# Two graph networks in one kernel: the residual's x by its own DMA, x loaded a pass ahead, x statistics in three pieces

## The chip, the cores and the metric

The kernel runs on one core of a Trainium2 chip. The metric is device time in microseconds, the median over runs. A core has a matrix engine (TensorE, PE in the rows; its weight loads are PEld), a vector engine (VectorE, DVE), a scalar engine (ScalarE, ACT), a general-purpose engine (GpSimd, POOL) and a queue engine that issues the DMAs here (SyncE, SP). Each runs its own list of instructions in order, and they wait for each other by semaphores.

## The reference, cut to what matters

There are 64 blocks of 128 nodes with 384 features each. Two networks of two layers run one after the other, each on the normalised input, and the input is added to the result:

```
h = maximum(layernorm(x), 0)
x = x + network_one(h, adj)
h = maximum(layernorm(x), 0)
x = x + network_two(h, adj)

# a layer of network one
u    = h @ h.T / sqrt(384)
d    = softmax(u) * adj
attn = d / (sum(d) + 1e-10)
ctx  = (attn * upper) @ (h @ wl.T + bl) + diag(attn) * (h @ ws.T + bs) + (attn * lower) @ (h @ wr.T + br)
h    = relu(layernorm(ctx) * g + beta)
```

A layer of network two masks two score matrices, `h @ (h @ Wleft.T).T` and the same with `Wright`, takes exp, multiplies by adj, divides by the row's sum, applies it to `h @ Wlin.T + b`, and normalises and rectifies in the same way. The x that is added at the end of each network is that network's unnormalised input.

## The kernel before, in words

Two blocks make a group (G = 2), and two groups run interleaved as streams 0 and 1. A pass takes one group of each stream through both layers, so a pass has four steps: step k = 0 and 1 are layer one of stream 0 and 1, step 2 and 3 are layer two of them. There are 16 passes in each network. The loop is written over k = 1, 2, 3, 4, where 4 is step 0 of the next pass. On every engine the order of the work is the order in which the code is written; nothing is scheduled.

Every matrix product is made in three passes of float32r (high x high, low x high, high x low; lines 67, 72, 77), so each operand has a high part, a rounded copy made by ScalarE, and a low part, the rest.

In a step of network one TensorE runs the six projections of the group (line 343, into three banks), the transpose of the masked attention, the transposes of the next step's normalised input (line 320), the context products, and last the scores of the next step (line 332). VectorE adds the biases (`proj_bias`, line 711: six a step, in the order left and right of block 0, left and right of block 1, self of both), takes the row maximum (685), multiplies exp by adj (`n_delta`, 697), masks the transposed attention (719), takes its diagonal (704) and low part (724), takes the low part of the next step's input (`hT_low`, 674 for layer one, 678 for layer two), and sums and measures the context (648, 652, 658). ScalarE makes the high parts (451, 495), exp (465), the normalisations (410, 419), and for layer two three ReLUs with scale and shift (431) and the high half of their result (438). GpSimd subtracts the low parts of the projections (534, four a step), does the powers (539, 546) and the scaling and shifting of the finished output (559, 566).

The x statistics are for the next pass's input of a stream: `x_stats_of` does two bn_stats (631), two aggregations (634) and adds epsilon (636), all in one place, in steps 1 and 2, behind the third bias and ahead of the fourth. GpSimd turns the variance into 1/sigma (`x_power`, 539) at the end of its part of that step; VectorE makes the shift behind `hT_low` (`x_shift_of`, 624); ScalarE normalises in the step after it (410).

The residual (665 in network one, 1300 in two) adds x from the tile `x_res`, a copy that ScalarE made of `x_in` (`keep_x`, 447 and 1091), so that `x_in` comes free for the next load. There is one `x_in`, `x_res`, `x_out` and `adj_in` per stream. SyncE's queue is one list: in network one the two x loads of the next pass are issued at the head of a pass, behind the store of stream 1 of the pass before, when the input is normalised and its copy made; then the loads of adj and the stores of x1, the network's result in HBM.

Of the kernel before, what the change touches and what calls it, by code (L numbers as in the profile page):

```python
# [10 lines left out]
G = 2  # L11
STREAMS = 2
# [5 lines left out]
PRE_EPS = 1e-5  # L18
# [104 lines left out]
def network_one(nc, shared, x, adj, weights, rows, columns, consts, x1):  # L123
# [10 lines left out]
    with ExitStack() as ctx:  # L134
# [81 lines left out]
        x_rstd_ready, x_shift_ready, x_res_ready = sem("x_rstd_ready"), sem("x_shift_ready"), sem("x_res_ready")  # L216
# [11 lines left out]
        def _(sp):  # L228
            def load_x(i, s, source=x_g):
                sp.dma_start(x_in[s][:], source[bass.ds(i * STREAMS + s, 1)].rearrange("a p b d -> (a p) b d")  # L230
                             ).then_inc(x_loaded[s], 16)

# [30 lines left out]
            for s in range(STREAMS):  # L263
                sp.sem_inc(x1_stored[s], 16)

            with sp.Fori(0, iters - 1) as it:

                a_normed, a_kept, b_normed, b_kept, a_adj_used, a_summed, b_adj_used, b_summed = (
                    sp.to_reg(v) for v in (
                        after(it, 0, 1, 1), after_group(it, 0, 1, 1),  # L270
                        after(it, 1, 1, 1), after_group(it, 1, 1, 1),
                        after(it, 2, G, G), after_group(it, 0, G, G),
                        after(it, 3, G, G), after_group(it, 1, G, G)))
                sp.wait_ge(o_ready, a_normed)
                sp.wait_ge(x_res_ready, a_kept)
                load_x(it + 1, 0)
                sp.wait_ge(o_ready, b_normed)
                sp.wait_ge(x_res_ready, b_kept)
                load_x(it + 1, 1)
                sp.wait_ge(delta_done, a_adj_used)  # L280
                load_adj(it + 1, 0)
                sp.wait_ge(x1_ready, a_summed)
                store_x1(it, 0)
                sp.wait_ge(delta_done, b_adj_used)
                load_adj(it + 1, 1)
                sp.wait_ge(x1_ready, b_summed)
                store_x1(it, 1)

            last = iters - 1
            for s in range(STREAMS):  # L290
                sp.wait_ge(x1_stored[s], 32)
                sp.wait_ge(o_ready, after(last, s, 1, 1))
                sp.wait_ge(x_res_ready, after_group(last, s, 1, 1))
                load_x(0, s, x1_g)
# [109 lines left out]
        def _(act):  # L404
# [39 lines left out]
            def keep_x(it, s):  # L444

                act.wait_ge(x_loaded[s % STREAMS], loads_until(it, s))
                act.activation(x_res[s % STREAMS][:], x_in[s % STREAMS][:], ACT.Copy).then_inc(x_res_ready, 1)

# [29 lines left out]
            def step(it, k, first=False, final=False, split=()):  # L478
# [24 lines left out]
                if k == 4:  # L503
# [951 lines left out]
```

## Time and profile before

| | |
|---|---|
| median of 3 runs | 1809.91 us (1808.45 to 1810.18) |
| the profiled execution, its own time | 1804.54 us |
| its span in the profile | 1802.8 us |
| TensorE busy | 1756.2 us, 97% |
| VectorE busy | 1448.8 us, 80% |
| ScalarE busy | 1076.6 us, 60% |
| GpSimd busy | 770.6 us, 43% |
| DMA engines, mean over the span | 38 GB/s, 68.79 MB in all |
| TensorE's granted clock | 0.996 of full speed |

The durations that the argument uses come from the profiled execution, which took 5.4 us less than the median of the runs. The profile's span begins with the first instruction and ends with the last. Network one fills the first half of it, to about 900 us, and network two the rest. Matmuls are pipelined and their ends are modelled, so the starts are the surer reading.

### The profile page before, as it was taken

The numbers are of one execution on the slowest core, as the hardware profiler recorded it, in microseconds if no ns is written. First come the engines' busy times: TensorE is split into PE (matmuls) and PEld (weight loads), VectorE is DVE, ScalarE is ACT, GpSimd is POOL, SyncE is SP. The second block draws the span as 40 slices with busy tenths as digits, with TensorE's granted clock in tenths as the row PEclk, the third lists the DMA queues.
The fourth block names the chain that finished last, engine by engine and source line by source line (L and its number), as shares of the span: only waits on it lengthen the run. The fifth ranks groups of instructions, "written<-read, shape, count | busy, mean of one in ns | idle before, by whom it ended". The sixth has DMA issues, their size and how long they took to land. (4 is left out here: it accounts for less than half of the span.)

```text
span 1802.8 us, 37733 instructions
## 1 busy us (share of the span) xinstructions
PE 1756.2 (97%) x11840; PEld 1713.9 (95%) x11840; DVE 1448.8 (80%) x3907; ACT 1076.6 (60%) x2222; POOL 770.6 (43%) x959
## 2 busy tenths in 40 slices
PE   7999999999999999999899999999999999999996
PEld 6999999999999999999799999999999999999996
DVE  6888888888888888888767777777877777777875
ACT  5565556566556555555656566666666665666664
POOL 4655566555666555666732222122212222221222
PEclk9999999999999999999999999999999999999998
DMA  5000111010111001110221011110011110111100
GB/s 180 26 30 29 41 38 41 15 40 29 41 38 40 15 29 41 41 38 18 77 73 42 9 41 32 41 41 28 21 32 41 41 41 9 41 32 41 41 18 18
DMA packets 55991, 68.79 MB, mean 38 GB/s; under 512 B 3616, under 2 KB 54304, under 8 KB 55968
## 3 DMA queue, kind: packets, MB, share of 16 engines
q1 hardware_dynamic: 55968, 68.51, 11.7%
q8 instruction: 12, 0.20, 0.0%
q14 instruction: 11, 0.09, 0.0%
HBM read 43.33 MB, written 25.17 MB: 38 GB/s over the span
## 5 line engine op out<-in xcount | busy, mean ns | idle before, releaser
L534 POOL TENSOR_TENSOR n_proj_lo<-n_proj,n_proj_hi 128x384 fp32r<-128x384 f32 x256 | 261.0, 1022 | 113.8 <-ACT n_proj_hi L451 113.1
L67 PE MATMUL n_ps_w<-n_w_hi,hT_halves 128*128 128x384 f32 x1152 | 272.2, 344 | 1.1 <-ACT n_ident_r L517 1.1
L77 PE MATMUL n_ps_w<-n_w_lo,hT_halves 128*128 128x384 f32 x1152 | 262.8, 335 | 0.0
L72 PE MATMUL n_ps_w<-n_w_hi,hT_halves 128*128 128x384 f32 x1152 | 262.7, 335 | 0.0
L451 ACT ACTIVATE n_proj_hi<-n_proj 128x384 fp32r<-128x384 f32 x256 | 133.1, 520 | 165.0 <-DVE n_proj L711 165.0
L1176 POOL TENSOR_TENSOR n_c_sigma<-n_c_var,n_half 128x2 f32<-128x2 f32 x64 | 44.6, 696 | 427.5 <-DVE n_c_var L1283 427.5
L72 PEld LDWEIGHTS n_ps_w<-n_w_hi,hT_halves 128*128 128x128 f32 x1152 | 206.3, 188 | 0.0
L77 PEld LDWEIGHTS n_ps_w<-n_w_lo,hT_halves 128*128 128x128 f32 x1152 | 206.0, 188 | 0.0
L67 PEld LDWEIGHTS n_ps_w<-n_w_hi,hT_halves 128*128 128x128 f32 x1152 | 195.2, 190 | 1.4 <-ACT n_ident_r L517 1.4
L711 DVE TENSOR_TENSOR n_proj<-n_ps_w,row 128x384 f32<-128x384 f32 x256 | 142.1, 555 | 49.4 <-PE n_ps_w L77 48.3
L1330 DVE TENSOR_TENSOR n_wh_lo<-n_ps_wh,n_wh_hi 128x512 fp32r<-128x512 f32 x192 | 132.9, 692 | 43.5 <-ACT n_wh_hi L1096 43.5
L1096 ACT ACTIVATE n_wh_hi<-n_ps_wh 128x512 fp32r<-128x512 f32 x192 | 113.6, 592 | 87.8 <-PE n_ps_wh L77 87.0
L442 ACT ACTIVATE n_u_cross<-n_ps_u 128x256 fp32r<-128x256 f32 x64 | 24.6, 384 | 151.4 <-PE n_ps_u L332 151.4
L1001 PE MATMUL n_ps_u<-n_wh_hi,hT_halves 128*128 128x256 f32 x384 | 113.1, 294 | 0.1
L1063 ACT ACTIVATE ctx_o<-ctx_o,n_c_shift,n_c_rstd 128x384 f32<-128x384 f32 x128 | 83.8, 702 | 44.4 <-DVE n_c_shift L1240 43.2
L1002 PE MATMUL n_ps_u<-n_wh_hi,hT_halves 128*128 128x256 f32 x384 | 108.0, 281 | 0.0
L1003 PE MATMUL n_ps_u<-n_wh_lo,hT_halves 128*128 128x256 f32 x384 | 107.6, 280 | 0.0
L544 POOL TENSOR_TENSOR n_c_var<-n_c_mv,n_eps_den 128x2 f32<-128x2 f32 x64 | 17.2, 269 | 205.8 <-DVE n_c_mv L658 205.8
L77 PE MATMUL n_ps_wh<-hT_halves,n_second_hi 128*128 128x256 f32 x576 | 102.6, 287 | 0.0
L72 PE MATMUL n_ps_wh<-hT_halves,next_lo 128*128 128x256 f32 x576 | 100.9, 284 | 0.0
L67 PE MATMUL n_ps_wh<-hT_halves,next_hi 128*128 128x256 f32 x576 | 100.8, 284 | 0.0
L77 PE MATMUL n_ps_wh<-hT_halves,next_hi 128*128 128x256 f32 x576 | 100.6, 284 | 0.0
(147 smaller groups left out, 4904.9 us busy)
## 6 DMA issues: line engine op xcount, KB each, us to landing
x_in<-x SPq DMA_DIRECT2D x64, 384.0 KB, 3.3
x<-x_out SPq DMA_DIRECT2D x32, 384.0 KB, 2.8
out<-x_out SPq DMA_DIRECT2D x32, 384.0 KB, 2.5
adj_in<-adj SPq DMA_DIRECT2D x64, 128.0 KB, 2.7
n_w_raw<-weights SPq DMA_DIRECT2D x9, 576.0 KB, 6.7
row<-rows SPq DMA_DIRECT2D x12, 192.0 KB, 8.6
w_raw<-weights SPq DMA_DIRECT2D x3, 576.0 KB, 8.5
const<-consts SPq DMA_DIRECT2D x1, 320.0 KB, 3.5
```

Of the source, the lines that this page charges most:

```text
L67: pe.matmul(out, a_hi, b_hi, start=(i == 0), stop=False)
L72: pe.matmul(out, a_lo, b_hi, start=False, stop=False)
L77: last = pe.matmul(out, a_hi, b_lo, start=False, stop=(i == len(pairs) - 1))
L451: act.activation(proj_hi[:, b, m], proj[:, b, m], ACT.Copy).then_inc(proj_hi_ready, 1)
L534: pool.tensor_tensor(proj_lo[:, b, m], proj[:, b, m], proj_hi[:, b, m].bitcast(F32), ALU.subtract).then_inc(proj_lo_ready, 1)
L711: dve.tensor_tensor(out, ps_w[:, n % 3, 0:D], row[:, ROW_BIAS + (k % STEPS // STREAMS) * 3 + m, :], ALU.add).then_inc(proj_out, 1)
L1001: pe.matmul(ps_u[:, b], h_hi, f_hi, start=(kt == 0), stop=False)
L1002: pe.matmul(ps_u[:, b], h_lo, f_hi, start=False, stop=False)
L1003: last = pe.matmul(ps_u[:, b], h_hi, f_lo, start=False, stop=(kt == KT - 1))
L1063: last = act.activation(ctx_o[s][:, b, :], ctx_o[s][:, b, :], ACT.Identity, bias=c_shift[:, b:b + 1], scale=c_rstd[:, b:b + 1])
L1096: act.activation(wh_hi[:, ht], ps_wh[:, n % 2], ACT.Copy).then_inc(wh_hi_ready, 1)
L1330: dve.tensor_tensor(wh_lo[:, ht], ps_wh[:, n % 2], wh_hi[:, ht].bitcast(F32), ALU.subtract).then_inc(wh_lo_ready, 1)
```

## The change

Four things are done. First, `keep_x` and its copy on ScalarE are gone from both networks; `x_res` is now loaded from HBM by a DMA of its own, `load_res`, behind the store that frees it, and the residual waits for that load. Second, in network one the x load of a stream is issued as soon as its `x_in` has been normalised, two passes ahead in the numbering (`it + 2`), from inside the pass (`turn`), ahead of that stream's store. Third, the x statistics of network one are cut in three: the first bn_stats behind the row maximum, the second ahead of `hT_low`, the aggregation and the variance around the context's mean. Fourth, the power on GpSimd and the shift on VectorE move into the step after, the power between GpSimd's second and third subtraction, the shift behind the attention's diagonal.

```diff
--- before.py
+++ after.py
...
+            def load_res(i, s):
+                sp.dma_start(x_res[s][:], x_g[bass.ds(i * STREAMS + s, 1)].rearrange("a p b d -> (a p) b d")
+                             ).then_inc(res_loaded[s], 16)
-
-            with sp.Fori(0, iters - 1) as it:
-
-                a_normed, a_kept, b_normed, b_kept, a_adj_used, a_summed, b_adj_used, b_summed = (
+                load_res(0, s)
+
+            def turn(it, load_next):
+                a_adj_used, a_normed, a_summed, b_adj_used, b_normed, b_summed = (
                     sp.to_reg(v) for v in (
-                        after(it, 0, 1, 1), after_group(it, 0, 1, 1),
-                        after(it, 1, 1, 1), after_group(it, 1, 1, 1),
-                        after(it, 2, G, G), after_group(it, 0, G, G),
-                        after(it, 3, G, G), after_group(it, 1, G, G)))
-                sp.wait_ge(o_ready, a_normed)
-                sp.wait_ge(x_res_ready, a_kept)
-                load_x(it + 1, 0)
-                sp.wait_ge(o_ready, b_normed)
-                sp.wait_ge(x_res_ready, b_kept)
-                load_x(it + 1, 1)
+                        after(it, 2, G, G), after(it, 4, 1, 1), after_group(it, 0, G, G),
+                        after(it, 3, G, G), after(it, 5, 1, 1), after_group(it, 1, G, G)))
                 sp.wait_ge(delta_done, a_adj_used)
                 load_adj(it + 1, 0)
+                sp.wait_ge(o_ready, a_normed)
+                load_next(0)
                 sp.wait_ge(x1_ready, a_summed)
                 store_x1(it, 0)
+                load_res(it + 1, 0)
                 sp.wait_ge(delta_done, b_adj_used)
                 load_adj(it + 1, 1)
+                sp.wait_ge(o_ready, b_normed)
+                load_next(1)
                 sp.wait_ge(x1_ready, b_summed)
                 store_x1(it, 1)
-
+                load_res(it + 1, 1)
+
+            for s in range(STREAMS):
+                sp.wait_ge(o_ready, after(0, s, 1, 1))
+                load_x(1, s)
+            with sp.Fori(0, iters - 2) as it:
+                turn(it, lambda s: load_x(it + 2, s))
             last = iters - 1
             for s in range(STREAMS):
                 sp.wait_ge(x1_stored[s], 32)
-                sp.wait_ge(o_ready, after(last, s, 1, 1))
-                sp.wait_ge(x_res_ready, after_group(last, s, 1, 1))
-                load_x(0, s, x1_g)
+            turn(last - 1, lambda s: load_x(0, s, x1_g))
             for i in range(6, 9):
                 load_weights(i)
             sp.wait_ge(delta_done, after(last, 2, G, G))
...
-
-            def keep_x(it, s):
-
-                act.wait_ge(x_loaded[s % STREAMS], loads_until(it, s))
-                act.activation(x_res[s % STREAMS][:], x_in[s % STREAMS][:], ACT.Copy).then_inc(x_res_ready, 1)
...
-                if k == 4:
-                    act.wait_ge(x1_ready, after_group(it, 0, G, G))
-                    keep_x(it, 2)
                 if not last:
                     copy_cross(it, k + 1)
-                if k == 4:
-                    act.wait_ge(x1_ready, after_group(it, 1, G, G))
-                    keep_x(it, 3)
...
             copy_cross(0, 0)
-            keep_x(0, 0)
             step(0, 0, first=True, split=(5,))
-            keep_x(0, 1)
...
             def step(it, k, split=(), first=False):
                 proj_low(it, k, 0, LEFT)
                 proj_low(it, k, 0, RIGHT)
+                if k in (2, 3):
+                    x_power(it, k)
...
-                if k in (1, 2):
-                    x_power(it, k + 1)
                 if k in (3, 4):
                     res_scale(it, k - 1)
                     res_shift(it, k - 1)
...
-            def x_stats_of(it, s):
+            def x_stats_of(it, s, b):
                 t = s % STREAMS
                 dve.wait_ge(x_loaded[t], loads_until(it, s))
-                for b in range(G):
-                    dve.bn_stats(x_stats[:, b, :], x_in[t][:, b, :]).then_inc(x_stats_done, 1)
+                dve.bn_stats(x_stats[:, b, :], x_in[t][:, b, :]).then_inc(x_stats_done, 1)
+
+            def x_mean_of(it, s):
+                t = s % STREAMS
                 carried_wait(x_stats_done, after_group(it, s, G, G))
                 for b in range(G):
                     dve.bn_aggr(x_mv[t][:, b, :], x_stats[:, b, :]).then_inc(x_mv_done, 1)
+
+            def x_var_of(it, s):
                 dve.wait_ge(x_mv_done, after_group(it, s, G, G))
-                dve.tensor_scalar(x_var[:], x_mv[t][:, :, 1], PRE_EPS, None, ALU.add).then_inc(x_var_ready, 1)
+                dve.tensor_scalar(x_var[:], x_mv[s % STREAMS][:, :, 1], PRE_EPS, None, ALU.add).then_inc(x_var_ready, 1)
...
                 s = k % STREAMS
-                dve.wait_ge(x_res_ready, after_group(it, s, 1, 1))
+                dve.wait_ge(res_loaded[s], loads_until(it, s))
...
             def step(it, k):
                 proj_bias(it, k, 0)
                 score_max(it, k)
+                if k in (1, 2):
+                    x_stats_of(it, k + 1, 0)
                 proj_bias(it, k, 1)
                 attention(it, k)
                 proj_bias(it, k, 2)
-                if k in (1, 2):
-                    x_stats_of(it, k + 1)
                 proj_bias(it, k, 3)
                 mask_attn(it, k)
                 attn_diagonal(it, k)
+                if k in (2, 3):
+                    x_shift_of(it, k)
                 attn_low(it, k)
                 proj_bias(it, k, 4)
                 if (k + 1) % STEPS < STREAMS:
@@ -741,14 +740,18 @@
                     proj_bias(it, k, 5)
                 else:
                     proj_bias(it, k, 5)
+                    if k in (1, 2):
+                        x_stats_of(it, k + 1, 1)
                     hT_low(it, k + 1)
-                if k in (1, 2):
-                    x_shift_of(it, k + 1)
                 context_sum(it, k, 0)
                 if k in (3, 4):
                     residual(it, k - 1, 0)
                 context_sum(it, k, 1)
+                if k in (1, 2):
+                    x_mean_of(it, k + 1)
                 context_mean(it, k)
+                if k in (1, 2):
+                    x_var_of(it, k + 1)
                 if k in (3, 4):
                     residual(it, k - 1, 1)
...
             for s in range(STREAMS):
                 sp.sem_inc(x_loaded[s], 16)
                 sp.sem_inc(adj_loaded[s], 16)
+            load_res(0, 0)
             sp.wait_ge(last_summed, G)
+            load_res(0, 1)
             sp.dma_start(x_g[x_g.shape[0] - 1], x_out[1][:]).then_inc(shared.x1_stored[1], 16)
             for s in range(STREAMS):
                 sp.wait_ge(shared.x1_stored[s], 16 * (iters + 1))
@@ -913,25 +929,25 @@
 
             with sp.Fori(0, iters - 1) as it:
 
-                a_normed, a_kept, a_adj_used, b_normed, b_kept, b_adj_used, a_summed, b_summed = (
+                a_normed, a_adj_used, b_normed, b_adj_used, a_summed, b_summed = (
                     sp.to_reg(v) for v in (
-                        after(it, 0, 1, 1), after_group(it, 0, 1, 1), after_group(it, 0, 2, 2),
-                        after(it, 1, 1, 1), after_group(it, 1, 1, 1), after_group(it, 1, 2, 2),
+                        after(it, 0, 1, 1), after_group(it, 0, 2, 2),
+                        after(it, 1, 1, 1), after_group(it, 1, 2, 2),
                         after_group(it, 0, G, G), after_group(it, 1, G, G)))
                 sp.wait_ge(o_ready, a_normed)
-                sp.wait_ge(x_res_ready, a_kept)
                 load_x(it + 1, 0)
                 sp.wait_ge(sides_done, a_adj_used)
                 load_adj(it + 1, 0)
                 sp.wait_ge(o_ready, b_normed)
-                sp.wait_ge(x_res_ready, b_kept)
                 load_x(it + 1, 1)
                 sp.wait_ge(sides_done, b_adj_used)
                 load_adj(it + 1, 1)
                 sp.wait_ge(sum_ready, a_summed)
                 store_out(it, 0)
+                load_res(it + 1, 0)
                 sp.wait_ge(sum_ready, b_summed)
                 store_out(it, 1)
+                load_res(it + 1, 1)
...
-                if k == 3 and not final:
-                    act.wait_ge(sum_ready, after_group(it, 0, G, G))
-                    keep_x(it, 2)
-                if k == 4:
-                    act.wait_ge(sum_ready, after_group(it, 1, G, G))
-                    keep_x(it, 3)
...
             linear_high(0, 0, 0)
-            keep_x(0, 0)
-            act.wait_ge(last_summed, G)
-            keep_x(0, 1)
             step(0, 0)
...
```

How VectorE's list changes in step 1 of network one, between the row maximum and the attention's mask; the projections' biases are `n_proj`. Before:

```order
L688 TENSOR_SCALAR n_exp_bias<-n_row_max 128x2
...
L711 TENSOR_TENSOR n_proj<-n_ps_w,row 128x384
...
L697 ISA n_delta,n_d_sum<-n_prob,adj_in 128x128
...
L711 TENSOR_TENSOR n_proj<-n_ps_w,row 128x384
...
L631 BN_STATS n_x_stats<-x_in 128x6 x2
...
L634 BN_AGGR n_x_mv<-n_x_stats 128x2 x2
L636 TENSOR_SCALAR n_x_var<-n_x_mv 128x2
...
L711 TENSOR_TENSOR n_proj<-n_ps_w,row 128x384
L719 TENSOR_TENSOR n_aT<-n_ps_ctx,const 128x512
```

And now, in the same place:

```order
L685 TENSOR_SCALAR n_exp_bias<-n_row_max 128x2
...
L623 BN_STATS n_x_stats<-x_in 128x6
...
L708 TENSOR_TENSOR n_proj<-n_ps_w,row 128x384
...
L694 ISA n_delta,n_d_sum<-n_prob,adj_in 128x128
...
L708 TENSOR_TENSOR n_proj<-n_ps_w,row 128x384
...
L716 TENSOR_TENSOR n_aT<-n_ps_ctx,const 128x512
```

One bn_stats stands ahead of the second bias, and nothing of the statistics is left ahead of the fourth.

The end of the same step on VectorE, from the two self projections (`n_own`) to the context's mean. Before:

```order
L711 TENSOR_TENSOR n_own<-n_ps_w,row 128x384
...
L678 TENSOR_TENSOR hT_halves<-n_hT,hT_halves 128x6x128
...
L624 SCALAR_TENSOR_TENSOR n_x_shift<-n_x_mv,n_x_rstd 128x2
...
L648 SCALAR_TENSOR_TENSOR ctx_o<-n_own,n_diag,n_ps_ctx 128x384
L652 BN_STATS n_c_stats<-ctx_o 128x6
...
L658 BN_AGGR n_c_mv<-n_c_stats 128x2 x2
```

And now:

```order
L708 TENSOR_TENSOR n_own<-n_ps_w,row 128x384
L623 BN_STATS n_x_stats<-x_in 128x6
...
L675 TENSOR_TENSOR hT_halves<-n_hT,hT_halves 128x6x128
...
L645 SCALAR_TENSOR_TENSOR ctx_o<-n_own,n_diag,n_ps_ctx 128x384
L649 BN_STATS n_c_stats<-ctx_o 128x6
...
L629 BN_AGGR n_x_mv<-n_x_stats 128x2 x2
L655 BN_AGGR n_c_mv<-n_c_stats 128x2 x2
L633 TENSOR_SCALAR n_x_var<-n_x_mv 128x2
```

The second bn_stats stands directly ahead of `hT_low`, and the shift behind it is gone to the next step.

GpSimd's list in step 2, behind the small operations of the context's normalisation, as it is now:

```order
L527 TENSOR_TENSOR n_proj_lo<-n_proj,n_proj_hi 128x384
...
L527 TENSOR_TENSOR n_proj_lo<-n_proj,n_proj_hi 128x384
L531 ISA
L532 TENSOR_TENSOR n_x_rstd<-n_x_var,minus_half 128x2
...
L527 TENSOR_TENSOR n_proj_lo<-n_proj,n_proj_hi 128x384
...
L527 TENSOR_TENSOR n_proj_lo<-n_proj,n_proj_hi 128x384
```

Before, the power for the same stream stood behind the four subtractions of the step ahead of this one.

## Rows read from the trace of the kernel before

**Rows 1.** Stretches inside each network: us, busy us per engine, granted clock, DMA share, GB/s.

```profile
core 0: us, PE busy (x) PEld busy (x) DVE busy (x) ACT busy (x) POOL busy (x), PEclk, DMA share, GB/s
100.00:700.00 600.00, 591.74 (x3593) 578.53 (x3592) 509.69 (x1403) 351.19 (x835) 362.31 (x462) 1.00 0.11 34
1000.00:1700.00 700.00, 699.90 (x5227) 685.15 (x5226) 551.44 (x1475) 434.74 (x785) 173.79 (x205) 1.00 0.10 32
```

**Rows 2.** Timeline, TensorE, the scores that begin steps 0, 1, 2, 3, 0, 0.

```profile
70.57 0.88 PE L332 MATMUL n_ps_u<-hT_halves 128*128 128x256 f32 x6
83.89 0.88 PE L332 MATMUL n_ps_u<-hT_halves 128*128 128x256 f32 x6
98.42 0.95 PE L332 MATMUL n_ps_u<-hT_halves 128*128 128x256 f32 x6 [0.48 <-DVE hT_halves L678]
111.82 0.95 PE L332 MATMUL n_ps_u<-hT_halves 128*128 128x256 f32 x6
125.21 0.88 PE L332 MATMUL n_ps_u<-hT_halves 128*128 128x256 f32 x6
...
838.21 0.88 PE L332 MATMUL n_ps_u<-hT_halves 128*128 128x256 f32 x6
```

**Rows 3.** The list of waits: us in total, times, longest us.

```profile
DVE n_x_stats L631 <- DMA x_in<-x: 9.9, 15, 3.9
...
PE n_ps_u L332 <- DVE hT_halves L678: 8.0, 17, 0.5
PE n_ps_oT L945 <- PEq L134: 7.8, 1, 7.8
```

**Rows 4.** Timeline, VectorE and ScalarE in step 1: start, duration, idle before.

```profile
91.57 1.02 DVE L631 BATCH_NORM_STATS2 n_x_stats<-x_in 128x6 f32<-128x384 f32 x2 [0.18 <-DMA x_in<-x]
...
93.12 0.56 DVE L711 TENSOR_TENSOR n_proj<-n_ps_w,row 128x384 f32<-128x384 f32 x1
...
94.85 1.46 ACT L431 ACTIVATE n_hT<-n_ps_oT,col 128x256 f32<-128x256 f32 x3
...
96.35 0.85 ACT L438 ACTIVATE hT_halves<-n_hT 128x768 fp32r<-128x768 f32 x1
...
97.32 0.96 DVE L678 TENSOR_TENSOR hT_halves<-n_hT,hT_halves 128x768 fp32r<-128x768 f32 x1 [0.51 <-ACT hT_halves L438]
```

**Rows 5.** Timeline, VectorE in steps 2 (first three) and 3.

```profile
102.78 0.56 DVE L711 TENSOR_TENSOR n_proj<-n_ps_w,row 128x384 f32<-128x384 f32 x1 [0.60 <-PE n_ps_w L77]
...
109.91 0.56 DVE L711 TENSOR_TENSOR n_own<-n_ps_w,row 128x384 f32<-128x384 f32 x1 [0.17 <-PE n_ps_w L77]
...
110.71 0.96 DVE L678 TENSOR_TENSOR hT_halves<-n_hT,hT_halves 128x768 fp32r<-128x768 f32 x1 [0.24 <-ACT hT_halves L438]
...
119.28 0.56 DVE L711 TENSOR_TENSOR n_proj<-n_ps_w,row 128x384 f32<-128x384 f32 x1 [1.00 <-PE n_ps_w L77]
```

**Rows 6.** Timeline, the x load's issue and its first reader, one later pass.

```profile
143.12 0.99 SPq L230 DMA_DIRECT2D x_in<-x  x2
...
147.12 0.56 DVE L631 BATCH_NORM_STATS2 n_x_stats<-x_in 128x6 f32<-128x384 f32 x1 [1.11 <-DMA x_in<-x]
```

**Rows 7.** Timeline, GpSimd and mask products in step 1, step 2, step 1.

```profile
88.70 2.07 POOL L534 TENSOR_TENSOR n_proj_lo<-n_proj,n_proj_hi 128x384 fp32r<-128x384 f32 x2
...
89.79 1.12 DVE L697 CUSTOM_DVE_ANT_0 n_delta<-n_prob,adj_in 128x128 f32<-128x128 f32 x1
...
103.87 0.28 DVE L697 CUSTOM_DVE_ANT_0 n_delta<-n_prob,adj_in 128x128 f32<-128x128 f32 x1
...
103.98 1.05 POOL L534 TENSOR_TENSOR n_proj_lo<-n_proj,n_proj_hi 128x384 fp32r<-128x384 f32 x1 [0.19 <-ACT n_proj_hi L451]
...
95.29 1.15 POOL L539 TENSOR_TENSOR n_x_rstd<-n_x_var,minus_half 128x2 f32<-128x2 f32 x1
```

**Rows 8.** ScalarE's copy in network one: count, ns shortest/median/longest.

```profile
L447 ACT ACTIVATE x_res<-x_in x32: 832/838/853, 14.4 to 854.8; 128x768 f32<-128x768 f32 x32
```

**Rows 9.** Timeline, network two: an x load's issue and its reader.

```profile
1038.10 0.39 SPq L892 DMA_DIRECT2D x_in<-x  x1
...
1049.68 1.02 DVE L1247 BATCH_NORM_STATS2 n_x_stats<-x_in 128x6 f32<-128x384 f32 x2
```

More of the change, by code:

```diff
@@ L215, in network_one @@
         x_stats_done, x_mv_done, x_var_ready = sem("x_stats_done"), sem("x_mv_done"), sem("x_var_ready")
-        x_rstd_ready, x_shift_ready, x_res_ready = sem("x_rstd_ready"), sem("x_shift_ready"), sem("x_res_ready")
+        x_rstd_ready, x_shift_ready = sem("x_rstd_ready"), sem("x_shift_ready")
+        res_loaded = [sem(f"res_loaded{s}") for s in range(STREAMS)]
         scaled_ready, shifted_done, x1_ready = sem("scaled_ready"), sem("shifted_done"), sem("x1_ready")
@@ L761, in _ @@
             dve.sem_inc(proj_out, 3)
-            x_stats_of(0, 0)
+            for b in range(G):
+                x_stats_of(0, 0, b)
+            x_mean_of(0, 0)
+            x_var_of(0, 0)
             x_shift_of(0, 0)
@@ L767, in _ @@
             weights_low(2)
-            x_stats_of(0, 1)
+            for b in range(G):
+                x_stats_of(0, 1, b)
+            x_mean_of(0, 1)
+            x_var_of(0, 1)
             x_shift_of(0, 1)
@@ L879, in network_two @@
         x_stats_done, x_mv_done, x_var_ready = sem("x_stats_done"), sem("x_mv_done"), sem("x_var_ready")
-        x_rstd_ready, x_shift_ready, x_res_ready = sem("x_rstd_ready"), sem("x_shift_ready"), sem("x_res_ready")
+        x_rstd_ready, x_shift_ready = sem("x_rstd_ready"), sem("x_shift_ready")
+        res_loaded = [sem(f"res_loaded{s}") for s in range(STREAMS)]
         scaled_ready, shifted_done, sum_ready = sem("scaled_ready"), sem("shifted_done"), sem("sum_ready")
@@ L893, in load_x, with load_res @@
                              ).then_inc(x_loaded[s], 16)
+            def load_res(i, s):
+                sp.dma_start(x_res[s][:], x_g[bass.ds(i * STREAMS + s, 1)].rearrange("a p b d -> (a p) b d")
+                             ).then_inc(res_loaded[s], 16)
             def load_adj(i, s):
@@ L1086, in copy_adjT @@
                                ACT.Copy).then_inc(adjT_ready, 1)
-            def keep_x(it, s):
-                act.wait_ge(x_loaded[s % STREAMS], loads_until(it, s))
-                act.activation(x_res[s % STREAMS][:], x_in[s % STREAMS][:], ACT.Copy).then_inc(x_res_ready, 1)
             def factor_high(it, k, ht):
@@ L1296, in residual @@
                 s = k % STREAMS
-                dve.wait_ge(x_res_ready, after_group(it, s, 1, 1))
+                dve.wait_ge(res_loaded[s], loads_until(it, s))
                 for b in range(G):
```

## The prediction, made before the changed kernel ran

> **What bounds the kernel now.** I read the busy time by stretches first. TensorE is busy for 699.90 of 700 us in network two, and for 591.74 of 600 us in network one [rows 1]. Network two therefore has nothing to win: whatever leaves ScalarE there leaves an engine that TensorE never waits for. All that the change can give lies in network one, where TensorE loses about 1.4%.
>
> Where it loses them is read from the starts of the score matmuls, one group in every step [rows 2]. I count a step from its scores to the next. Steps 0, 1, 2 and 3 of one block pair take 13.32, 14.53, 13.40 and 13.39 us (83.89 - 70.57, and so on). Fourteen whole passes from 70.57 to 838.21 take 767.64 us, 54.83 each, so an average step 1 takes 54.83 - 13.32 - 13.40 - 13.39 = 14.72 us: 1.40 more than step 0, which does the same matmuls. That is where the loss lies.
>
> What step 1 waits for is in the list of waits [rows 3]: the scores wait for hT_low (line 678), 17 times, 0.5 at most. The wait is the end of a chain that is late for 5 us before it. The timeline of step 1 shows this chain [rows 4], with the times counted from the step's scores at 83.89: the x statistics start at 7.68, held 0.18 by the DMA of x; the fourth projection's bias can only follow at 9.23; then ScalarE's three ReLUs at 10.96, the high half at 12.46, hT_low at 13.43, and 1.10 later the next scores, at 14.53. In step 3, which has no x statistics, the same bias runs at 7.46 (119.28 - 111.82), there as soon as TensorE has the projection ready [rows 5]. So 1.77 us of lateness stem from the statistics and from the x that lands late for them.
>
> **The change part by part.** *The statistics, first cut.* One bn_stats takes 0.56, and two back to back 1.02 [rows 4, 6], so one costs the next instruction about 0.47. Before, two of them, two aggregations and the variance stood ahead of the fourth bias in steps 1 and 2. Now only one stands early, ahead of the second bias. In step 2 there is free time for it, since that bias waits 0.60 for TensorE (102.78 in [rows 5]); in step 1 VectorE is later (it has just done the residual) and the mask products (line 697) move back by up to 0.47. Before, the second of these was held to 1.12 by GpSimd, whose two operations ran without a gap from 88.70 to 90.77 [rows 7]. GpSimd's second one needs the bias that now also comes 0.47 later, so I expect the order of step 2, where the product slips in ahead (103.87, 0.28 long, against GpSimd's 103.98). That would finish the products near 6.2 instead of 7.0. Should it stay behind, they finish near 7.1, and the fourth bias at 7.46 is hardly touched. So this piece costs 0, with a bound of 0.3 a step above. GpSimd's power (1.15, the last row of [rows 7]) moves between the second and third subtraction of the step that follows. It starts today as soon as the last subtraction ends, 2.17 behind the fourth bias's start (95.29 - 93.12). With that bias at 7.46 the last subtraction ends near 9.6, or 10.8 if the power pushes it by its whole length, and the next scores come at 13.4: 0.
>
> *The statistics, second and third cut.* With the fourth bias at 7.46, the ReLUs and the high half all come 1.77 earlier: the high half ends at 13.31 - 1.77 = 11.54, and hT_low could start at 11.65. But the second bn_stats now stands directly ahead of it, behind the sixth bias. In step 2 this bias starts at 11.49 (109.91 - 98.42), held by TensorE [rows 5]; in step 1 it can start 0.07 earlier, as scores that were not delayed take 0.88 and not 0.95 [rows 2]. Bias and bn_stats cost 0.47 each, so hT_low starts at 11.42 + 0.94 = 12.36 in step 1 and at 11.49 + 0.94 = 12.43 in step 2. From hT_low to the scores it takes 1.10 and 1.11 (14.53 - 13.43; 13.40 - 12.29) [rows 2, 4, 5]. Step 1 becomes 13.46 us, and step 2 becomes 13.54, 0.14 longer than now: ScalarE's lateness there is replaced by a bn_stats in the way. Aggregation and variance go to the end of the step, ahead of the next step's first bias. With their own waits they take 93.12 - 91.57 - 0.94 = 0.61 today [rows 4]; with the early bn_stats that makes 1.08 ahead of a second bias that has 0.60 to spare in step 2, so it is at most 0.48 late there, which is what step 1 bears anyhow: 0. The x shift stands behind the fourth bias, one small operation, with 0.7 us to spare before the high half is wanted (12.36 - 11.65): 0.
>
> *The order of loads.* x is now loaded a pass ahead, from step 2, and not after the store of step 0's residual. In the worst pass now it is issued at 143.12 and read at 147.12, with VectorE waiting 1.11 for it [rows 6]. All x waits together are 9.9 us, 3.9 of them the first load [rows 3], so 6.0 us over fourteen steps. They are inside the 14.72 and must not be counted twice. The new load has more than two steps, so this wait goes.
>
> *The residual's x by DMA.* 32 copies of 0.84 us per network leave ScalarE [rows 8]. Step 1's chain runs over VectorE up to its ReLUs, so I take 0 for them there as well; all of them together are 32 x 0.84 = 27 us of an engine that is busy 351 us of 600 [rows 1]. In exchange 64 loads of 384 KB are added, queued behind the stores. The DMA engines are busy 11% of the time in either network [rows 1]; a load has almost a whole pass of 54.8 us until its residual, so nothing waits: 0. In network two the x load now stands behind one more load of its queue, about 0.5 us of issue; before, x was issued at 1038.10 and read at 1049.68 [rows 9], 11.6 us later, so this is covered also.
>
> *Ends.* The hand-over between the networks idles TensorE for 7.8 us [rows 3]. Its chain runs over GpSimd, which gets a power of 1.15 in its way and the last weights' high halves some 1 us earlier: I take 0, bounds 1.2 either way. Start and tail keep their chains: 0.
>
> *Sum.* Steps 1 and 2 go from 14.72 + 13.40 = 28.12 to 13.46 + 13.54 = 27.00: 1.12 us a pass, times 16 passes, is 17.9 us. From the profiled execution's 1804.54 us (span 1802.8 and 1.7 around it) this makes 1786.6. The median of the runs shown, 1809.91, stands 5.4 above that execution, so the forecast for a median is 1792.0.
>
> **The rivals.** *More is won.* If the bn_stats ahead of hT_low hides in some wait, steps 1 to 3 all come down to 13.32, and 54.83 - 53.28 = 1.55 a pass, 24.8 in all, give 1785.1. Against it: VectorE is in order, and the sixth bias is bound to TensorE.
>
> *Less is won.* The early bn_stats in step 1 and the power in step 2 push the mask products or the fourth bias behind one more GpSimd operation, and hT_low comes 0.3 later in both steps: 16 x (1.12 - 0.60) = 8.3, and 1801.6. For it: a product is held to 1.12 today.
>
> *The lateness only changes its owner.* The step's length is set by something the statistics do not touch, and step 1 stays near 14.7: no change, 1809.9. Against it: steps with and without statistics differ by just this amount [rows 2].
>
> *Slower.* hT_low reads two SBUF tensors, as the mask product does, which took 1.12 beside GpSimd and 0.28 without it [rows 7]. If a GpSimd subtraction, pushed back by the moved power, comes to lie on hT_low in steps 1 and 2, each hold costs up to 1.02: 16 x (2 x 1.02 - 1.12) = 14.7 slower, 1824.6. It decides from a hold of 0.56 a step. Against it: the last subtraction ends by 10.8 as worked out above, 1.6 us before hT_low starts. The Trainium skill, SBUF — State Buffer, section "SBUF: two separate sides", has the rule for it: a VectorE operation with two SBUF inputs and a GpSimd operation take one port pair in turn, each for its whole length. By that rule this rival comes whenever the two overlap; the trace agrees for the mask product.
>
> **How the numbers follow.** Forecast 0.62 (its own range 1788 to 1796), more 0.08, less 0.16, no change 0.08, slower 0.06. The range runs from "more" to "less", 1785 to 1801.5, which holds 0.86 of them. A change of 0.2%, 3.6 us, is about what a measurement of this kernel can tell; so faster 0.86, the same 0.08, slower 0.06.
>
> **What would show it.** Right: score to score, step 1 near 13.46 and step 2 near 13.54, step 0 unchanged; no wait of the statistics for x but the first; the fourth bias near 7.46 in step 1; hT_low starting right behind a bn_stats, and the scores still waiting for hT_low by some 0.1 to 0.2; network two at 55.2 us a pass as now. Wrong: a mask product of 1.1 us in step 2, an hT_low longer than 0.96, a bias that waits behind bn_stats while TensorE is ready, a residual that waits for its load, or gaps of TensorE in network two.

## The result and the profile after

The changed kernel takes 1786.36 us (median of 4 runs, 1785.98 to 1786.71); the kernel before, measured beside it, takes 1810.05 us (4 runs, 1808.45 to 1811.6). The ratio is 0.9872, 95% interval 0.9861 to 0.9884: 23.7 us less, where 17.9 were forecast. The profiled execution of the changed kernel took 1786.28 us (span 1784.5). Between the two profiled executions the gain is 1804.54 - 1786.28 = 18.3 us, so the forecast of the profile (1786.6) held, and the rest of the gain is in what separated the median of before from its profile.

The stretches inside the two networks, as [rows 1] has them of before (us, busy time of each engine, granted clock, DMA share, GB/s):

```profile
core 0: us, PE busy (x) PEld busy (x) DVE busy (x) ACT busy (x) POOL busy (x), PEclk, DMA share, GB/s
100.00:700.00 600.00, 600.00 (x3669) 592.95 (x3668) 509.76 (x1432) 344.17 (x834) 357.88 (x470) 1.00 0.16 48
1000.00:1700.00 700.00, 699.94 (x5232) 685.32 (x5231) 550.19 (x1471) 417.36 (x762) 171.92 (x202) 1.00 0.15 49
```

Network one has filled up from 591.74 to 600.00 us of TensorE in 600, and network two stands where it stood. The starts of the scores, which answer to [rows 2]; the scores are now line 338, and 70.03 begins step 0:

```profile
70.03 0.88 PE L338 MATMUL n_ps_u<-hT_halves 128*128 128x256 f32 x6
83.34 0.88 PE L338 MATMUL n_ps_u<-hT_halves 128*128 128x256 f32 x6
96.77 0.95 PE L338 MATMUL n_ps_u<-hT_halves 128*128 128x256 f32 x6
110.30 0.95 PE L338 MATMUL n_ps_u<-hT_halves 128*128 128x256 f32 x6
123.69 0.88 PE L338 MATMUL n_ps_u<-hT_halves 128*128 128x256 f32 x6
```

The steps take 13.31, 13.43, 13.53 and 13.39 us, the pass 53.66. All fourteen passes take 53.66 or 53.67; before, they took 54.46 to 55.54. The waits, against [rows 3]:

```profile
DVE n_x_stats L623 <- DMA x_in<-x: 3.9, 1, 3.9
PE n_ps_u L338 <- DVE hT_halves L671: 2.0, 1, 2.0
```

Only the first load of x is still waited for, and the scores' 17 waits for the later hT_low are gone from the list; what is left is the one at the start of the program, which the kernel before has too (line 671 is hT_low of layer one, line 675 of layer two). Step 1 on VectorE, ScalarE and GpSimd, against [rows 4, 7]; its scores start at 83.34:

```profile
87.79 0.56 DVE L623 BATCH_NORM_STATS2 n_x_stats<-x_in 128x6 f32<-128x384 f32 x1
...
88.73 0.65 DVE L694 CUSTOM_DVE_ANT_0 n_delta<-n_prob,adj_in 128x128 f32<-128x128 f32 x1
...
89.31 0.28 DVE L694 CUSTOM_DVE_ANT_0 n_delta<-n_prob,adj_in 128x128 f32<-128x128 f32 x1
...
89.53 0.55 DVE L708 TENSOR_TENSOR n_proj<-n_ps_w,row 128x384 f32<-128x384 f32 x1
90.73 0.56 DVE L708 TENSOR_TENSOR n_proj<-n_ps_w,row 128x384 f32<-128x384 f32 x1 [0.66 <-PE n_ps_w L77]
...
92.46 1.46 ACT L437 ACTIVATE n_hT<-n_ps_oT,col 128x256 f32<-128x256 f32 x3
93.95 0.85 ACT L444 ACTIVATE hT_halves<-n_hT 128x768 fp32r<-128x768 f32 x1
...
91.06 2.04 POOL L527 TENSOR_TENSOR n_proj_lo<-n_proj,n_proj_hi 128x384 fp32r<-128x384 f32 x2 [0.58 <-ACT n_proj_hi L452]
...
94.73 0.56 DVE L708 TENSOR_TENSOR n_own<-n_ps_w,row 128x384 f32<-128x384 f32 x1 [0.63 <-PE n_ps_w L77]
95.21 0.55 DVE L623 BATCH_NORM_STATS2 n_x_stats<-x_in 128x6 f32<-128x384 f32 x1
95.67 0.94 DVE L675 TENSOR_TENSOR hT_halves<-n_hT,hT_halves 128x768 fp32r<-128x768 f32 x1
```

Counted from the scores: the first bn_stats at 4.45, the third bias at 6.19, the fourth at 7.39 (9.23 before), the ReLUs at 9.12 (10.96), the high half at 10.61 (12.46), hT_low at 12.33 (13.43), right behind a bn_stats. ScalarE is done with the high half at 11.46, so it no longer sets hT_low: the sixth bias at 11.39, for which VectorE waits 0.63 us on TensorE, and the bn_stats behind it do. So it is in step 2, whose scores start at 96.77:

```profile
109.21 0.94 DVE L675 TENSOR_TENSOR hT_halves<-n_hT,hT_halves 128x768 fp32r<-128x768 f32 x1
```

This is 12.44 behind the scores, again right behind a bn_stats.

### The profile page after: what moved, and what is told of

Read it like the earlier page. It is cut to its first block and busy times, and to the rows that moved or that the text cites. A ratio compares the mean times of both kernels' runs of the same rounds, so it can differ in the third digit from the quotient of the medians.

```text
span 1784.5 us, 37687 instructions
## 1 busy us (share of the span) xinstructions
PE 1749.5 (98%) x11840; PEld 1717.1 (96%) x11840; DVE 1435.3 (80%) x3907; ACT 1028.8 (58%) x2158; POOL 758.1 (42%) x959
```

## The experiments

Ten more executions were profiled: eight of other kernels, in the table, and two of the kernel before. The pass is the mean of fourteen, from the first scores of step 0 to the scores fourteen passes later, divided by 14. The ratio and its 95% interval are against the kernel before as measured beside each: 1810.05 for the changed kernel, 1810.21 for the four below it, 1809.23 for the last four. Those three medians of one kernel differ by 1.0 us, so a gap of 1 us between two rows of different groups says nothing.

| kernel | us | ratio to before | 14 passes of scores | a pass |
|---|---|---|---|---|
| before (profile shown) | 1810.05 | 1 | 70.57 to 838.21 | 54.83 |
| changed | 1786.36 | 0.9872 [0.9861, 0.9884] | 70.03 to 821.36 | 53.67 |
| loads only | 1798.59 | 0.9935 [0.9921, 0.9948] | 70.66 to 832.22 | 54.40 |
| cut only | 1872.11 | 1.0338 [1.0323, 1.0354] | 70.08 to 904.23 | 59.58 |
| cut and loads, ScalarE's copy | 1786.22 | 0.9867 [0.9852, 0.9882] | 69.14 to 820.48 | 53.67 |
| bn_stats ahead of the bias | 1779.12 | 0.9825 [0.9811, 0.9838] | 69.77 to 814.95 | 53.23 |
| both ahead of hT_low | 1800.96 | 0.9953 [0.9936, 0.997] | 71.04 to 835.39 | 54.60 |
| first bn_stats later | 1786.46 | 0.9873 [0.9856, 0.9889] | 70.81 to 822.53 | 53.69 |
| GpSimd on hT_low | 1805.49 | 0.9981 [0.9972, 0.9991] | 71.69 to 839.50 | 54.84 |
| GpSimd before hT_low | 1786.37 | 0.9874 [0.9857, 0.989] | 70.13 to 821.44 | 53.67 |

**Loads alone.** The changed kernel's loads and residual DMA, with the statistics, the power and the shift in their old places:

```
-                sp.wait_ge(o_ready, a_normed)
-                sp.wait_ge(x_res_ready, a_kept)
-                load_x(it + 1, 0)
...
+                sp.wait_ge(o_ready, a_normed)
+                load_next(0)
                 sp.wait_ge(x1_ready, a_summed)
                 store_x1(it, 0)
+                load_res(it + 1, 0)
```

> The changed kernel's loads and residual DMA in both networks; x statistics, GpSimd power and x shift stay in one piece where they stood before the change. Both theories: VectorE waits for x once, at the first load (3.9 us in all, 9.9 before). The statistics of step 1 then start when VectorE comes to them, 0.18 earlier than in the step shown and earlier still in the passes where x was late, so the mean step 1 goes from 14.72 us to about 14.3; steps 0, 2 and 3 stay at 13.32, 13.40 and 13.39. 0.42 us a pass, about 7 us: a profiled execution near 1797.5 against 1804.5. Theory A (x lands at a different time in every execution, and the profiled execution of the kernel before was one with little lateness, which is why its timed runs stand 5.4 us above it): with no wait for x left the timed runs agree with the profiled execution, median near 1797.5, 12 us faster than before. Rival B (the 5.4 us come from something that the change's loads do not touch): the timed runs stand 5 us above their profiled execution again, near 1802.5, 7 us faster.

Step 1 takes 14.25 to 14.37 us in every pass. The list of waits of this kernel:

```profile
PE n_ps_u L338 <- DVE hT_halves L671: 7.8, 17, 0.5
...
DVE n_x_stats L624 <- DMA x_in<-x: 4.0, 1, 4.0
```

The scores still wait 17 times, 0.5 us at most, for hT_low, while x is never late: the lateness of x and the place of the statistics are two causes. The profiled execution took 1797.99 us and the median is 1798.59, so nothing like 5.4 us stands between them any more. The loads are worth 11.6 us of median, and theory A (the 5.4 us were waits for x that landed later) has its first support.

**The kernel before, twice more.** Unchanged, to read its waits in other executions.

> The kernel before, unchanged, profiled once more, on another day of its life. Theory A (the executions of the kernel before differ by how late x lands): this execution's own time less its statistics' waits for x beyond the first load is the same as in the profile shown, 1804.5 - 6.0 = 1798.5 us, within 1 us; if it takes about 1810 us, as its timed runs did, its waits for x come to 15 us in all, 11 of them beyond the first. Rival B (something else makes that difference): the waits for x stay near 6 us beyond the first while the time is near 1810 us.

> The kernel before, unchanged, profiled a third time. As for the second: by theory A its own time less the waits for x beyond the first load is 1798.5 us within 1; by rival B the waits do not follow the time.

They took 1810.72 and 1809.26 us. The waits for x, first of the second profile, then of the third:

```profile
DVE n_x_stats L631 <- DMA x_in<-x: 15.8, 16, 3.8
```

```profile
DVE n_x_stats L631 <- DMA x_in<-x: 14.1, 15, 3.9
```

Less the waits beyond the first load, the three executions take 1804.54 - 6.0 = 1798.5, 1810.72 - 12.0 = 1798.7 and 1809.26 - 10.2 = 1799.1 us: the same within 0.6, and the loads-only kernel's time. Theory A holds. The profile that the prediction worked from was the odd one: the 28 other executions of this kernel on record took 1807.08 us or more. The timeline of the second profile, step 1 with its scores at 84.39, shows what differs:

```profile
89.01 1.00 SPq L230 DMA_DIRECT2D x_in<-x  x2
...
92.71 1.02 DVE L631 BATCH_NORM_STATS2 n_x_stats<-x_in 128x6 f32<-128x384 f32 x2 [0.82 <-DMA x_in<-x]
```

The load is issued 4.62 behind the scores; in the profile of the prediction this was 4.57 to 4.63 in all fourteen passes. There the statistics could start 7.49 to 8.61 behind the scores, here 7.91 to 8.77. The issue is equally early, and the same transfer lands later. Why it does in one execution and not in another stays open (the second and third ran on one chip; on which the first ran is not on record).

**The cut alone.** Statistics, power and shift as in the changed kernel; loads and copy as before.

```
+                if k in (1, 2):
+                    x_stats_of(it, k + 1, 0)
                 proj_bias(it, k, 1)
                 attention(it, k)
                 proj_bias(it, k, 2)
-                if k in (1, 2):
-                    x_stats_of(it, k + 1)
...
+                    if k in (1, 2):
+                        x_stats_of(it, k + 1, 1)
                     hT_low(it, k + 1)
```

> The x statistics cut in three pieces with GpSimd's power and the x shift moved as in the changed kernel; loads and ScalarE's copy of x as before the change. My theory (the early cut needs x a pass ahead): x of step 2 lands between 7.6 and 8.6 us behind the scores of step 1, but the first bn_stats now asks for it at 4.4, ahead of the second bias on the same engine. VectorE waits some 3.5 us there, the products and the fourth bias go to 11 or later instead of 9.23, so step 1 becomes 16.5 to 18 us in place of 14.72, and the kernel is slower, 1840 to 1860 us. Rival (the cut alone is what helps, and x could come when it likes): step 1 near 13.5 us, kernel near 1790 us.

It is 3.4% slower, more than I expected: step 1 takes 18.7 to 20.1 us, the others are as in the changed kernel. VectorE in step 1, scores at 83.39, and TensorE in the same step:

```profile
91.79 0.56 DVE L630 BATCH_NORM_STATS2 n_x_stats<-x_in 128x6 f32<-128x384 f32 x1 [3.88 <-DMA x_in<-x]
```

```profile
90.06 0.69 PE L77 MATMUL n_ps_w<-n_w_lo,hT_halves 128*128 128x384 f32 x3
93.35 0.43 PE L360 MATMUL n_ps_ctx<-const,n_delta 128*128 128x128 f32 x2 [2.61 <-DVE n_d_sum L701]
94.61 1.02 PE L320 MATMUL n_ps_oT<-const,ctx_o 128*128 128x128 f32 x6 [0.82 <-ACT ctx_o L419]
...
96.39 1.16 PE L72 MATMUL n_ps_w<-n_w_hi,hT_halves 128*128 128x384 f32 x3
97.35 1.16 PE L77 MATMUL n_ps_w<-n_w_lo,hT_halves 128*128 128x384 f32 x3
...
98.98 0.68 PE L72 MATMUL n_ps_w<-n_w_hi,hT_halves 128*128 128x384 f32 x3
```

VectorE's wait of 3.88 us is the one expected. What I had left out stands on TensorE: after idling 2.61 and 0.82 us it does three matmuls of the same shape in 1.16 us and not 0.68. They start 0.96 apart (96.39 to 97.35) and, from 98.98 on, 0.52 (98.98 to 99.50). The granted clock, the last number but two of a row, shows why: over this step 1 it is 0.91 and over the step 2 behind it 1.00, and inside step 1 it is 0.50 from 96 to 98 us and 1.00 again from 99.5, the two levels of 1.2 and 2.4 GHz:

```profile
83.39:102.25 18.86, 15.43 (x84) 14.62 (x83) 11.26 (x32) 8.27 (x20) 6.52 (x10) 0.91 0.20 63
102.25:115.77 13.52, 13.52 (x84) 13.23 (x83) 11.27 (x35) 9.08 (x21) 6.05 (x9) 1.00 0.04 10
96.00:98.00 2.00, 2.00 (x8) 2.00 (x8) 1.00 (x1) 1.97 (x5) 1.06 (x2) 0.50 0.00 0
99.50:101.50 2.00, 2.00 (x13) 2.00 (x13) 1.28 (x3) 0.00 (x0) 0.00 (x0) 1.00 0.00 0
```

The four groups of matmuls from 95.28 to 98.98 take 3.70 us; the same four take 2.17 in the changed kernel (91.33 to 93.50). These 1.53 us and the wait of 3.88 make up the 5.4 us by which this step is longer than the changed kernel's 13.43. So the cut cannot come without the earlier load.

**The copy on ScalarE.** Cut and early loads in network one, but the residual's x is copied by ScalarE there, so each early load also waits for its copy, and network two is the old one.

```
-                load_res(it + 1, 0)
...
+                if k == 4:
+                    act.wait_ge(x1_ready, after_group(it, 0, G, G))
+                    keep_x(it, 2)
```

> Network one: statistics cut as in the changed kernel and x loaded a pass ahead, but the residual's x is copied by ScalarE as before; network two as before the change. My theory (the residual's own DMA is worth nothing by itself, since no step's chain waits for ScalarE's copies or for those loads): steps 13.32, 13.4, 13.5 and 13.4 us, within 0.2% of the changed kernel, 1784 to 1790 us. Rival (the 27 us that leave ScalarE in each network are part of the gain): the copies in step 0 hold back what ScalarE does for the next scores, step 0 or 1 longer by up to 0.84 us each, 1793 to 1800 us.

1786.22 against 1786.36 us, and the same steps. The residual's own DMA is worth nothing by itself, in either network.

**The second bn_stats ahead of the sixth bias.**

```
-                    proj_bias(it, k, 5)
                     if k in (1, 2):
                         x_stats_of(it, k + 1, 1)
+                    proj_bias(it, k, 5)
                     hT_low(it, k + 1)
```

> The changed kernel with the second bn_stats put ahead of the sixth bias instead of behind it, so that it runs while VectorE waits for TensorE's last projection. My theory (in steps 1 and 2 the next scores come late only by the 0.47 us of the bn_stats that stands between the sixth bias and hT_low): hT_low starts at about 11.9 behind the scores, TensorE no longer waits, steps 1 and 2 fall from 13.42 and 13.53 to 13.32; step 3 may stay at 13.40. 0.3 us a pass, 5 us: near 1781.5. Rival (TensorE is bound by its own instructions in these steps and the matmuls' own time is 13.4 to 13.5): steps unchanged, 1786.4.

1779.12 us, 7.2 less than the changed kernel: the fastest of all. VectorE in step 1 (scores at 83.07), and then the scores of steps 1, 2 and 0:

```profile
93.74 0.54 DVE L623 BATCH_NORM_STATS2 n_x_stats<-x_in 128x6 f32<-128x384 f32 x1
94.48 0.56 DVE L708 TENSOR_TENSOR n_own<-n_ps_w,row 128x384 f32<-128x384 f32 x1 [0.20 <-PE n_ps_w L77]
94.95 0.95 DVE L675 TENSOR_TENSOR hT_halves<-n_hT,hT_halves 128x768 fp32r<-128x768 f32 x1
```

```profile
83.07 0.88 PE L338 MATMUL n_ps_u<-hT_halves 128*128 128x256 f32 x6
96.39 0.88 PE L338 MATMUL n_ps_u<-hT_halves 128*128 128x256 f32 x6
...
123.00 0.88 PE L338 MATMUL n_ps_u<-hT_halves 128*128 128x256 f32 x6
```

The bn_stats now lies in the 0.63 us that VectorE waited, hT_low comes at 11.88, and every step takes 13.30 to 13.32. Step 3 falls too, from 13.40: scores that start late take 0.95 us and not 0.88, which would put some of step 2's lateness into step 3. In the changed kernel neither the waits of the matmuls nor TensorE's busy time showed these 0.44 us a pass. The weight loads showed them twice. Their waits for the scores, first in the changed kernel, then here:

```profile
PEld n_ps_u L338 <- issue: 10.4, 33, 2.4
```

```profile
PEld n_ps_u L338 <- issue: 3.0, 1, 3.0
```

The longest is the one at the start; the other 32, two in each pass, were 0.25 us each and are gone. The profile puts them down to "issue", but moving the bn_stats away from hT_low ended them. The busy time of the weight loads, here:

```profile
100.00:700.00 600.00, 600.00 (x3699) 598.45 (x3698) 508.31 (x1445) 345.32 (x839) 359.44 (x474) 1.00 0.16 49
```

TensorE reads 600.00 busy in both, the weight loads 592.95 us there and 598.45 here. The Trainium skill, Perfetto Trace Analysis, section "Identifying the Most-Contended Engine", says that matmul busy time is not a good measure of how near TensorE is to its limit, and names the busy share of the weight loads, beside the share of peak work done, to judge it by. These two kernels agree with it: 592.95 and 598.45 where TensorE reads 600.00 in both.

**Both bn_stats ahead of hT_low**, the double dose, and **the first bn_stats later**, behind the third bias:

```
-                if k in (1, 2):
-                    x_stats_of(it, k + 1, 0)
                 proj_bias(it, k, 1)
...
                     proj_bias(it, k, 5)
                     if k in (1, 2):
+                        x_stats_of(it, k + 1, 0)
                         x_stats_of(it, k + 1, 1)
                     hT_low(it, k + 1)
```

and for the other run:

```
-                if k in (1, 2):
-                    x_stats_of(it, k + 1, 0)
                 proj_bias(it, k, 1)
                 attention(it, k)
                 proj_bias(it, k, 2)
+                if k in (1, 2):
+                    x_stats_of(it, k + 1, 0)
                 proj_bias(it, k, 3)
```

> The changed kernel with both bn_stats in one place, behind the sixth bias and ahead of hT_low (the double dose of the second cut). My theory (what stands between the sixth bias and hT_low is paid in full by TensorE, 0.47 us for each bn_stats): hT_low starts 0.47 later in steps 1 and 2, step 1 goes from 13.42 to 13.89 and step 2 from 13.53 to 14.0; 0.94 us a pass, 15 us, near 1801.4. Rival (hT_low has slack before the next scores): 1786 us, steps unchanged.

> The changed kernel with the first bn_stats behind the third bias, ahead of the fourth, and not ahead of the second. My theory (what counts is that at most one bn_stats, with no wait, stands ahead of the fourth bias; the place among the first three biases is worth nothing, since the fourth bias waits 0.66 us for TensorE): the mask product may take 1.1 us again, but the fourth bias still comes when TensorE has its projection, at 7.4 to 7.6 of step 1, and the steps stay at 13.42 and 13.53; 1784 to 1789 us. Rival (the early place lets the mask product slip in ahead of GpSimd, 0.28 us long and not 1.1, and this is needed): the fourth bias 0.3 us or more later, 16 x 2 x 0.3, near 1796 us at most, less where TensorE's own work covers it.

The double dose takes 1800.96 us, 14.6 more, as expected; its scores now wait visibly:

```profile
98.31 0.95 PE L338 MATMUL n_ps_u<-hT_halves 128*128 128x256 f32 x6 [0.42 <-DVE hT_halves L675]
112.25 0.95 PE L338 MATMUL n_ps_u<-hT_halves 128*128 128x256 f32 x6 [0.42 <-DVE hT_halves L675]
```

The first bn_stats later costs nothing that the median can tell, 1786.46 us; step 1 takes 13.45 to 13.49. But my number for the fourth bias missed. In step 1, scores at 84.12:

```profile
89.16 0.96 DVE L694 CUSTOM_DVE_ANT_0 n_delta<-n_prob,adj_in 128x128 f32<-128x128 f32 x1
...
90.05 1.12 DVE L694 CUSTOM_DVE_ANT_0 n_delta<-n_prob,adj_in 128x128 f32<-128x128 f32 x1
...
92.03 0.53 DVE L708 TENSOR_TENSOR n_proj<-n_ps_w,row 128x384 f32<-128x384 f32 x1
```

Both mask products are held, and the fourth bias comes at 7.91 with no wait on TensorE, 0.52 later than in the changed kernel. The step still takes 13.49, for VectorE had 0.63 us to spare ahead of the sixth bias; 0.26 of them are left here. So the place matters for the fourth bias, but that much lateness of it is forgiven.

**GpSimd on hT_low, and its control**, which lacks the line with the wait.

```
+                if k in (1, 2):
+                    pool.wait_ge(proj_out, after(it, k, 6, 9))
+                    pool.tensor_tensor(spare[:], row[:, ROW_LN, :], row[:, ROW_LN + 1, :], ALU.subtract)
                 for i in split:
```

> The changed kernel with one GpSimd operation added in steps 1 and 2: the difference of two constant rows into a tile that nobody reads, 128 x 384, released by the sixth bias, so that it lies on hT_low. It leaves nothing out. Theory of the rival in the prediction (an operation of VectorE with two SBUF inputs and one of GpSimd hold each other off for their whole length): the GpSimd operation starts near 12.0 behind the scores and takes 1.0, hT_low, due at 12.33, comes at 13.0, 0.7 us late in each of the two steps, 16 x 1.4 = 22 us, near 1808. Other theory (only the mask product, which reads PSUM, shows such a hold, or the two just slow down a little): within 0.2 us a step, 1786 to 1792 us.

> The control to the run before it: the same added GpSimd operation in steps 1 and 2 without the wait, so that it follows GpSimd's last subtraction at 9.8 behind the scores and ends at 10.8, 1.5 us before hT_low. Both theories: steps as in the changed kernel, 1785 to 1788 us; if it is slower, then it is GpSimd's extra work and not its place on hT_low that costs.

1805.49 us with the operation on hT_low, 1786.37 with it ahead: it is the place that costs, 19.1 us, 0.6 us in each of 32 steps. (The mask product reads two SBUF tensors; the aside on PSUM in the first expectation was wrong.) Step 1 with the operation on hT_low:

```profile
96.99 0.55 DVE L627 BATCH_NORM_STATS2 n_x_stats<-x_in 128x6 f32<-128x384 f32 x1
97.16 1.02 POOL L593 TENSOR_TENSOR n_spare<-row 128x384 f32<-128x384 f32 x1 [2.21 <-DVE n_own L712]
97.46 1.53 DVE L679 TENSOR_TENSOR hT_halves<-n_hT,hT_halves 128x768 fp32r<-128x768 f32 x1
```

hT_low takes 1.53 us where it took 0.94: it starts 0.72 ahead of GpSimd's end (98.18) and is 0.59 longer. The control shows the same hold the other way round:

```profile
92.77 0.94 DVE L724 TENSOR_TENSOR n_aT_lo<-n_aT,n_aT_hi 128x512 fp32r<-128x512 f32 x1 [0.36 <-ACT n_aT_hi L497]
93.12 1.49 POOL L592 TENSOR_TENSOR n_spare<-row 128x384 f32<-128x384 f32 x1
```

There GpSimd, second to start, takes 1.49 and not 1.02. The Trainium skill, SBUF — State Buffer, section "SBUF: two separate sides", says that whichever of the two starts first keeps the shared port pair for its whole instruction; both rows agree: hT_low ends 0.81 us behind GpSimd's operation, and in the control GpSimd's ends 0.90 behind VectorE's.

## Why the prediction came out as it did, point by point

- **Where the time lies.** As predicted: step 1's chain through the statistics. With cut and loads step 1 goes to 13.43 (13.46 forecast) and step 2 to 13.53 (13.54); the fourteen passes to 53.67 each, 1.16 less than before against 1.12. So neither "less is won" (hT_low 0.3 later) nor "the lateness only changes its owner" (step 1 near 14.7) came.
- **First bn_stats, cost 0.** The products end at 6.2, as worked out, but by another split: the first was held to 0.65, the second took 0.28. The fourth bias came at 7.39 (7.46 forecast). The later-placed bn_stats adds that even 0.5 us there would have cost step 1 only some 0.05.
- **Second bn_stats ahead of hT_low.** It was 12.33, forecast 12.36, in step 1 and 12.44, forecast 12.43, in step 2, and the double dose adds about 0.5 us a step. The scores' wait, put at 0.1 to 0.2, is not on their matmuls but on their weight loads, 0.25 in each of the two steps, and moving the bn_stats away gave back 0.44 us a pass.
- **Power, shift, aggregation: 0.** Not run by themselves, so only the rows speak for it. In step 2 the second bias, which might have been 0.48 late, comes at 101.13, 4.36 behind the scores, as before (102.78 - 98.42), and GpSimd's last subtraction ends 9.69 behind them, 2.75 ahead of hT_low.
- **The rival "more is won"** asked for hT_low without a bn_stats in its way. As I said, VectorE's order forbade it in this kernel; one line moved, and the pass is 53.23, against the 53.28 of that rival.
- **The load of x.** Mechanism right (the wait goes), size wrong. The term "6.0 us over fourteen steps" was that of one execution with little lateness; two others had 10.2 and 12.0.
- **The step from profile to median** is the one that failed. I carried the 5.4 us between profile and median over as a constant. They were waits for x, as the two further profiles and the loads-only run show, and the change removes them: the median fell by 23.7 and not 17.9, to 1786.36 and not 1792.0. The loads take 11.6 of it (1810.21 to 1798.59), the cut, on top of them, the other 12.2 (1798.59 to 1786.36). The steps came as forecast, but the median lies outside the range I gave that forecast, 1788 to 1796. That the wide range, from 1785, still holds it is luck: it reaches so far down for the sake of "more is won", whose steps of 13.32 did not come.
- **Residual by DMA, and network two: 0.** Shown by the run with ScalarE's copy, and by TensorE's 699.94 us of 700 in network two.
- **Ends: 0 within 1.2.** The gap at the hand-over is 7.8 us again. Step 0 of the first pair took 17.57 us in the profile of before and 18.10 after, but 18.18 and 18.09 in the other two of before: not the change.
- **The rival "slower"** needed a GpSimd operation on hT_low. The hold it rests on is real, about 0.6 us when forced; it didn't come, for in step 1 GpSimd's last subtraction ended at 9.76 (91.06 + 2.04 - 83.34), 2.6 us ahead of hT_low.

## What to carry to other kernels

A difference between the timed runs and the profiled execution is a finding, not an offset: look for a wait that varies (a transfer read soon after its issue), and count it to the gain of whatever removes it. When work is cut off a chain, put each piece where its engine already waits for another one, ahead of that wait and not behind it: the same bn_stats cost 7.2 us behind the sixth bias, and ahead of it the steps that have one take no longer than the others. And an early consumer needs its load moved first, or the two halves of one change have opposite signs.

## What the runs showed of the hardware that was not expected

- The same loads of 384 KB, issued at the same place of the step (4.6 us behind the scores), made VectorE wait 6.0, 10.2 and 12.0 us in three executions of one kernel, the first load left out.
- TensorE's clock: after gaps of 2.61 and 0.82 us, the granted clock was 0.50 from 96 to 98 us, the lower of its two levels (1.2 GHz for 2.4), and three matmuls took 1.16 us for 0.68; a wait of 3.88 us on VectorE made a step 18.86 us long that takes 13.43 with x in time, 5.4 more.
- VectorE and GpSimd hold each other in both directions: hT_low 1.53 for 0.94, GpSimd's operation 1.49 for 1.02.
